# A causal mask of attention scores: mask products on TensorE replaced by affine selections on GpSimd

## The chip, the cores and the metric

The kernel runs on one core of a Trainium2 chip. The metric is the device time of one execution in microseconds, the median of several. Engines are named as the profile names them: PE (TensorE, matrix products) with PEld (its weight loads), DVE (VectorE), ACT (ScalarE), POOL (GpSimd) and SP (the queue that issues most transfers). Each engine works through its own queue in order and waits on semaphores that others raise.

## The reference

Four layers work on 8 sequences of 128 tokens and 128 channels; each is a cross attention and a feed-forward block, added through a gate. The feed-forward block of the first layer begins with a latent attention over each sequence of its own, and that alone is causal:

```python
scores = jnp.einsum('bqhd,bkhd->bhqk', qq, kk) * scale
causal = jnp.tril(jnp.ones((S, S), dtype=bool))
scores = jnp.where(causal[None, None], scores, jnp.finfo(scores.dtype).min)
probs = jax.nn.softmax(scores, axis=-1)
y = jnp.einsum('bhqk,bkhd->bqhd', probs, v).reshape(B, S, H)
```

There are 16 heads of 8 channels, half of them rotated by position (rope). A mixture of experts follows.

## The kernel before

All attention is written as a stream of *steps*, one for each sequence and attention map. The first stream has 24: steps 0 to 15 are the first layer's cross attention (two maps for each sequence, `L0X`), steps 16 to 23 the latent attention (`MLA`), one for each of the 8 sequences. The code of each engine runs over *slots* (`slots_of`); slot t holds the second half of step t (`me`), the first half of step t + 1 (`nx`), the end of step t - 1 (`old`) or t - 2, and in turn the projections of a pair of sequences further ahead (`front` in odd slots, `back` and `norm` in even ones). The order in a slot is written out by hand for each engine and is the same whenever the engine runs.

A step handles the 16 heads in 4 groups of 4. The first half (`scores`, L829) makes scores of a group with queries on the partitions and takes row maxima on DVE. The maxima are transposed (`transpose_max`), copied by ACT and DVE and stand ready as rows. The second half (`shifted`, L848) makes the scores again, now with keys on the partitions, minus the maxima, in a bank of 128x512; ACT takes the exponentials into `probs[:, g, :]` (L1264); `values` (L865) multiplies them with the padded values, one column of which is 1 and so gives the sum. PE's order in a slot is: scores 0, shifted 0, scores 1, shifted 1, (projections), scores 2, shifted 2, scores 3, (projections), values 0 and 1, the transpose of an earlier output, shifted 3, `transpose_max`, an output projection, values 2 and 3. Then the next slot begins with its scores 0.

A masked layer puts one more product ahead of each score product: `masked` (L825) multiplies the identity with a table of zeros and large negative numbers (bf16, repeated for the 4 heads) and so starts the bank's sum. For `MLA` the table is `causal_b`, with one half for each of the two orientations; 8 steps of 4 groups give 32 mask products in `scores` and 32 in `shifted`.

POOL does small work in the same slots: roots for the norm ahead (`input_roots`), padded values of step t + 1 (`pad_values`, L579), the head norm of the first layer's second maps (`head_norm`, `head_scale`: o_mix, o_sq, a power over 128x16, o_n; for the last time in slot 16, for step 15), and for a pair of latent sequences ahead the rope sums (`rope_sums`, L572; the second needs DVE's second rotation, which DVE does after the maxima of the slot are ready) and the low parts of the split numbers (`low_parts`, L565), which need ACT's high parts; ACT makes those after it has copied the products of the slot's values (`products`, L1201). PE's key products of the next slot (L795) wait for the low parts. The latter two are done in the odd slots 13, 15, 17 and 19.

Of the kernel before, what the change touches and what calls it, by code (L numbers as in the profile page):

```python
# [38 lines left out]
BF16 = mybir.dt.bfloat16  # L39
I32 = mybir.dt.int32  # L40
ALU = mybir.AluOpType
# [121 lines left out]
def flamingo(nc, a, out):  # L163
    ctx = ExitStack()
    with ctx:
# [32 lines left out]
        causal_b = sb("causal_b", [P, 2, P], BF16)  # L198
# [148 lines left out]
        sh_ready, exp_done, pv_ready = sem("sh_ready"), sem("exp_done"), sem("pv_ready")  # L347
# [180 lines left out]
        def _(pool):  # L528
# [4 lines left out]

            pool.memset(neg_half[:, :], -0.5).then_inc(set_pool, 1)
# [32 lines left out]
            def rope_sums(u):  # L567

                for which in range(2):
                    pool.wait_ge(rope_done, 2 * (u.k - MLA_K) + which + 1)  # L570
                    wait(pool, (qhi_ready, khi_ready)[which], u.n if which == 0 else u.k)
                    pool.tensor_tensor(qk_f[:, which, :, :], rope_t[:, which, 0, :, :], rope_t[:, which, 1, :, :], ALU.add).then_inc(rope_sum, 1)  # L572

# [26 lines left out]
            def attention(stream):  # L600
                for slot in slots_of(stream):
# [10 lines left out]
                    if slot.nx and slot.nx.u.fresh:  # L612
                        pad_values(slot.nx)
                    if slot.old and slot.old.u.layer is L0X and slot.old.u.m == 1:
                        head_norm(slot.old)
                        head_scale(slot.old)
                    if slot.front and slot.front.layer is MLA:
                        rope_sums(slot.front)
                        low_parts(slot.front)
# [86 lines left out]
        def _(pe):  # L706
# [112 lines left out]
            def mask_of(q, transposed):  # L819
                if q.u.layer is MLA:  # L820
                    return causal_b[:, transposed:transposed + 1, :].broadcast_to([P, NG, P])
                m = mask_t if transposed else mask_b
                return m[:, q.b:q.b + 1, :].broadcast_to([P, NG, P])
# [24 lines left out]
            def shifted(q, g):  # L848
# [7 lines left out]
                dst, mask = SHIFT[g % 2], q.u.layer.mask  # L856
# [7 lines left out]
            def values(q, g):  # L864
# [4 lines left out]
                pe.wait_ge(exp_done, NG * q.s + g + 1)  # L869
                for j in range(QUAD):  # L870
                    m = pe.matmul(PV[32 * j:32 * j + 32, g * P:(g + 1) * P], v_pad[:, q.e, QUAD * g + j, :],  # L871
                                  probs[:, g, j * P:(j + 1) * P], start=True, stop=True)
# [531 lines left out]
        def _(dve):  # L1404
# [513 lines left out]
            def chores(t):  # L1918
# [17 lines left out]
                if t == 5:  # L1936
                    dve.wait_ge(ld_const, 16 * 2)
                    dve.tensor_scalar(before_b[:, :], const[:, 2, :], 0.0, None, ALU.is_lt)
                    dve.tensor_copy(causal_b[:, :, :], const[:, 1:3, :]).then_inc(set_dve, 1)
# [132 lines left out]
```

## Time and profile before

| | us |
|---|---|
| median of 3 runs | 747.08 |
| lowest, highest | 747.01, 748.76 |
| the profiled execution | 746.52 |
| its span, first to last instruction | 744.6 |
| PE busy | 535.4 |
| DVE busy | 356.3 |
| ACT busy | 247.3 |
| POOL busy | 169.1 |

The profiled execution took 1.92 us more than its span. The latent slots 16 to 23 lie from 148.44 to 222.40 us of the span; slot 16 begins at 148.44, 17 at 160.07, 18 at 172.30, 19 at 181.94, 20 at 190.95, 21 at 202.11, 22 at 209.18 and 23 at 216.37 (a slot is taken from the first mask product of its scores). Products on PE overlap, so the lengths of their rows add up to more than the time; what one takes of PE is the distance between starts, or its piece in the chain of waits. "Idle before" is the time for which an engine stood before an instruction, with the one that released it.

### The profile page before, as it was taken

The numbers are of one execution on the slowest core, as the hardware profiler recorded it, in microseconds if no ns is written. First come the engines' busy times: TensorE is split into PE (matmuls) and PEld (weight loads), VectorE is DVE, ScalarE is ACT, GpSimd is POOL, SyncE is SP. The second block draws the span as 40 slices with busy tenths as digits, with TensorE's granted clock in tenths as the row PEclk, the third lists the DMA queues.
The fourth block names the chain that finished last, engine by engine and source line by source line (L and its number), as shares of the span: only waits on it lengthen the run. The fifth ranks groups of instructions, "written<-read, shape, count | busy, mean of one in ns | idle before, by whom it ended". The sixth has DMA issues, their size and how long they took to land.

```text
span 744.6 us, 12384 instructions
## 1 busy us (share of the span) xinstructions
PE 535.4 (72%) x4169; PEld 365.9 (49%) x4169; DVE 356.3 (48%) x1039; ACT 247.3 (33%) x497; POOL 169.1 (23%) x218
## 2 busy tenths in 40 slices
PE   3899999898994995799623772799957122069991
PEld 2566666665653563566423661566632121037661
DVE  4567677666433665666530112455542656012432
ACT  2356655444452221365401220255434100022220
POOL 3106415351102000100125661100000100713332
PEclk9999999999995997799955996599977555569996
DMA  7221221222210114332004573222200000124423
GB/s 213 57 68 44 62 67 43 53 57 57 52 43 0 30 47 194 72 76 68 15 12 157 183 207 123 58 58 57 58 2 0 0 0 1 52 66 127 122 87 99
DMA packets 72421, 51.85 MB, mean 70 GB/s; under 512 B 8992, under 2 KB 65440, under 8 KB 72368
## 3 DMA queue, kind: packets, MB, share of 16 engines
q1 hardware_dynamic: 66432, 38.04, 19.6%
q0 software_dynamic: 4176, 11.93, 5.0%
q10 hardware_dynamic: 1760, 1.19, 0.6%
q8 instruction: 31, 0.51, 0.3%
q14 instruction: 22, 0.18, 0.1%
HBM read 23.85 MB, written 8.41 MB: 43 GB/s over the span
## 4 chain that ended last, share of the span: by engine, by line
PE 59%; DVE 11%; issue 8%; POOL 7%; DMA 7%; ACT 5%; SPq 1%; DVEq 0%; POOLq 0%; ACTq 0%
PE bank L842 6%; PE bank L859 6%; PE bank L861 5%; PE bank L871 4%; PE bank L1116 4%; PE bank L827 4%; PE bank L988 3%; PE bank L795 3%; PE bank L796 3%; PE bank L883 3%; PE bank L1126 2%; PE bank L996 2%; POOL slot_rows L685 2%; ACT q_st L1250 2%; PE bank L976 1%
## 5 line engine op out<-in xcount | busy, mean ns | idle before, releaser
L1264 ACT ACTIVATE probs<-bank 128x512 f32<-128x512 f32 x160 | 95.5, 597 | 103.4 <-PE bank L861 102.2
L1496 DVE TENSOR_REDUCE neg_max<-bank 128x4 f32<-128x512 f32 x160 | 107.4, 686 | 28.5 <-PE bank L842 26.9
L842 PE MATMUL bank<-k_blk,q_st 128*128 128x512 f32 x160 | 85.9, 542 | 4.3 <-DMA k_blk<-k_st 1.3
L859 PE MATMUL bank<-q_blk,k_st 128*128 128x512 f32 x160 | 81.5, 510 | 0.7 <-DVE max_t L1502 0.6
L861 PE MATMUL bank<-max_t,selm 128*128 128x128 bf16 x640 | 65.3, 226 | 0.0
L871 PE MATMUL bank<-probs,v_pad 128*32 128x128 f32 x1280 | 59.5, 282 | 4.3 <-ACT probs L1264 4.2
L861 PEld LDWEIGHTS bank<-max_t,selm 128*128 128x128 bf16 x640 | 37.3, 100 | 38.5 <-issue 37.9
L795 PE MATMUL bank<-qk_hi,sel 128*128 128x256 f32 x144 | 45.3, 335 | 13.9 <-DVE qk_lo L1482 8.0
L579 POOL COPY v_pad<-v_st 128x128 f32<-128x128 f32 x32 | 11.5, 360 | 139.2 <-PE bank L871 130.7
L1116 PE MATMUL bank<-kv,w_all 128*128 128x320 f32 x128 | 40.7, 464 | 1.8 <-DVE hid L1854 1.0
L871 PEld LDWEIGHTS bank<-probs,v_pad 128*32 128x32 f32 x1280 | 27.6, 108 | 28.6 <-ACT probs L1264 14.6
L796 PE MATMUL bank<-qk_lo,sel 128*128 128x256 f32 x144 | 41.6, 309 | 0.0
L795 PEld LDWEIGHTS bank<-qk_hi,sel 128*128 128x128 f32 x144 | 31.0, 215 | 19.1 <-issue 18.9
L553 POOL TENSOR_TENSOR rstd<-ve,neg_half 128x2 f32<-128x2 f32 x12 | 8.4, 701 | 128.9 <-DVE ve L1426 128.9
L842 PEld LDWEIGHTS bank<-k_blk,q_st 128*128 128x128 f32 x160 | 32.4, 203 | 10.7 <-ACT q_st L1250 6.3
L859 PEld LDWEIGHTS bank<-q_blk,k_st 128*128 128x128 f32 x160 | 32.1, 200 | 8.2 <-issue 4.3
L1502 DVE TENSOR_TENSOR max_t<-bank,max_t 16x128 bf16<-16x128 f32 x40 | 11.2, 280 | 51.9 <-ACT max_t L1270 51.5
L695 POOL DMA_INDIRECT token_sums<-x_in,token_of x24 | 22.5, 939 | 57.8 <-DVE x_in L1835 52.9
L988 PE MATMUL bank<-x_t,w_all 128*128 128x512 f32 x64 | 32.0, 628 | 0.0
L796 PEld LDWEIGHTS bank<-qk_lo,sel 128*128 128x128 f32 x144 | 31.6, 219 | 0.8
L1116 PEld LDWEIGHTS bank<-kv,w_all 128*128 128x128 f32 x128 | 23.7, 198 | 14.8 <-DVE hid L1854 4.8
L1382 ACT ACTIVATE kv<-bank 128x320 f32<-128x320 f32 x8 | 3.5, 437 | 78.3 <-PE bank L1107 78.3
(307 smaller groups left out, 1032.1 us busy)
## 6 DMA issues: line engine op xcount, KB each, us to landing
q_blk<-q_st SPq DMA_DIRECT2D x160, 64.0 KB, 2.0
k_blk<-k_st SPq DMA_DIRECT2D x128, 64.0 KB, 2.0
w_all<-in_g SPq DMA_DIRECT2D x8, 256.0 KB, 2.9
w_all<-in_u SPq DMA_DIRECT2D x8, 256.0 KB, 3.1
w_all<-in_d SPq DMA_DIRECT2D x8, 256.0 KB, 2.8
slot_rows<-acc SPq DMA_DIRECT2D x1, 1440.0 KB, 7.5
token_sums<-acc SPq DMA_DIRECT2D x1, 1216.0 KB, 10.0
x_slot<-slot_rows SPq DMA_DIRECT2D x16, 72.0 KB, 2.1
```

The costliest lines, as they stand in the source:

```text
L695: pool.indirect_dma_start(token_sums, bass.IndirectOffsetOnAxis(ap=token_of[0:n, p, t:t + 1], axis=0), y_slot[0:n, p, t, :], None).then_in ...
L795: pe.matmul(cut, sel[:, 2 * which * NG + g, :], pair(qk_hi[:, which, :, :]), start=True, stop=False)
L796: m = pe.matmul(cut, sel[:, (2 * which + 1) * NG + g, :], pair(qk_lo[:, which, :, :]), start=False, stop=True)
L827: pe.matmul(dst[:, :].rearrange("p (g k) -> p g k", g=NG), ident_b[:, :], mask_of(q, transposed), start=True, stop=False, skip_group_check ...
L842: pe.matmul(dst[:, :], q_st[:, q.e, g, :], k_blk[:, q.e, g, :], start=not mask, stop=True, skip_group_check=True).then_inc(s_ready, 1)
L859: pe.matmul(dst[:, :], k_st[:, q.u.k % 2, q.e, g, :], q_blk[:, q.e, g, :], start=not mask, stop=False, skip_group_check=True)
L861: m = pe.matmul(dst[:, j * P:(j + 1) * P], selm[:, QUAD * g + j, :], max_t[:, q.e, :], start=False, stop=True, skip_group_check=True)
L871: m = pe.matmul(PV[32 * j:32 * j + 32, g * P:(g + 1) * P], v_pad[:, q.e, QUAD * g + j, :], probs[:, g, j * P:(j + 1) * P], start=True, sto ...
L988: m = pe.matmul(bank[2 * c + th][:, :], w_up[:, p, c, 0:P], x_t[:, th * HALF:(th + 1) * HALF], start=True, stop=True)
L1116: m = pe.matmul(bank[2 * c + k % 2][:, 0:CAP], w_up[:, p, c, f], x_slot_t[:, p, :], start=True, stop=True)
L1264: act.activation(probs[:, g, :], SHIFT[g % 2][:, :], ACT.Exp, scale=q.u.layer.scale).then_inc(exp_done, 1)
L1496: dve.tensor_reduce(neg_max[:, q.e, QUAD * g:QUAD * (g + 1)], SCORE[g % 2][:, :].rearrange("p (h k) -> p h k", h=QUAD), AX_X, ALU.max, neg ...
```

## The change

In `shifted`, the mask product is left out for the latent attention (it stays for the masked cross attention `L2X`, and in `scores` for both). The exponentials of later keys are now taken as they come, and a new function on POOL, `drop_future`, sets them to zero in `probs`, in place, by one affine selection over a group's 128x512 elements: an element stays where query minus key is not negative. `values` waits for it as well, by the semaphore `dropped`. The mask table loses its transposed half.

```diff
+            def drop_future(q, g):
+
+                pool.wait_ge(exp_done, NG * q.s + g + 1)
+                heads = probs[:, g, :].rearrange("p (j q) -> p j q", j=QUAD)
+                pool.affine_select(heads, heads, [[0, QUAD], [1, P]], ALU.is_ge, zero, base=0, channel_multiplier=-1).then_inc(dropped, 1)
...
+                    causal = slot.me and slot.me.u.layer is MLA
+                    if causal:
+                        drop_future(slot.me, 0)
+                        drop_future(slot.me, 1)
                     if slot.old and slot.old.u.layer is L0X and slot.old.u.m == 1:
                         head_norm(slot.old)
                         head_scale(slot.old)
+                    if causal:
+                        drop_future(slot.me, 2)
                     if slot.front and slot.front.layer is MLA:
                         rope_sums(slot.front)
+                    if causal:
+                        drop_future(slot.me, 3)
+                    if slot.front and slot.front.layer is MLA:
                         low_parts(slot.front)
...
-                dst, mask = SHIFT[g % 2], q.u.layer.mask
+                dst, mask = SHIFT[g % 2], q.u.layer is L2X
...
                 pe.wait_ge(exp_done, NG * q.s + g + 1)
+                if q.u.layer is MLA:
+                    pe.wait_ge(dropped, NG * (q.s - 2 * FIRST[8].n) + g + 1)
...
-                dve.tensor_copy(causal_b[:, :, :], const[:, 1:3, :]).then_inc(set_dve, 1)
+                dve.tensor_copy(causal_b[:, :], const[:, 1, :]).then_inc(set_dve, 1)
```

On POOL the selections come to stand among the work of the slots. Before, slot 16 from its padded values on, and slot 17 (from the second COPY) with rope sums and low parts:

```order
L579 COPY v_pad<-v_st 128x16x8 [waits pv_ready,v_ready]
L586 TENSOR_TENSOR o_mix<-o_map 128x128 [waits on_ready,o_norm]
L588 TENSOR_TENSOR o_sq<-o_mix 128x128 [waits mixed]
L594 TENSOR_TENSOR h_rstd<-h_ve,neg_half 128x16 [waits hve_ready]
L597 TENSOR_TENSOR o_n<-o_mix,h_rstd 128x128 [waits ont_ps,hrstd_ready]
L579 COPY v_pad<-v_st 128x16x8 [waits pv_ready,v_ready]
L572 TENSOR_TENSOR qk_f<-rope_t 128x256 [waits qhi_ready,rope_done]
L572 TENSOR_TENSOR qk_f<-rope_t 128x256 [waits khi_ready,rope_done]
L565 TENSOR_TENSOR qk_lo<-qk_f,qk_hi 128x256 [waits qhi_ready,queries_ps,keys_ps]
L565 TENSOR_TENSOR qk_lo<-qk_f,qk_hi 128x256 [waits khi_ready]
```

After, the same stretch, up to the last selection of slot 17:

```order
L586 COPY v_pad<-v_st 128x16x8 [waits pv_ready,v_ready]
L579 AFFINE_SELECT probs<-probs 128x512 [waits exp_done] x2
L593 TENSOR_TENSOR o_mix<-o_map 128x128 [waits on_ready,o_norm]
L595 TENSOR_TENSOR o_sq<-o_mix 128x128 [waits mixed]
L601 TENSOR_TENSOR h_rstd<-h_ve,neg_half 128x16 [waits hve_ready]
L604 TENSOR_TENSOR o_n<-o_mix,h_rstd 128x128 [waits ont_ps,hrstd_ready]
L579 AFFINE_SELECT probs<-probs 128x512 [waits exp_done] x2
L586 COPY v_pad<-v_st 128x16x8 [waits pv_ready,v_ready]
L579 AFFINE_SELECT probs<-probs 128x512 [waits exp_done] x3
L573 TENSOR_TENSOR qk_f<-rope_t 128x256 [waits qhi_ready,rope_done]
L573 TENSOR_TENSOR qk_f<-rope_t 128x256 [waits khi_ready,rope_done]
L579 AFFINE_SELECT probs<-probs 128x512 [waits exp_done]
```

Two selections now stand ahead of the head norm of slot 16 and two behind it; in slot 17 the fourth stands behind both rope sums and ahead of the low parts.

On PE, the end of slot 22 before, from the transpose of an output (L891) on: mask product, shifted scores of group 3 (L859 and the maxima, L861), transpose of the maxima, output projection, values of groups 2 and 3 (L871):

```order
L891 MATMUL bank<-const,o_n 128x128 [waits o_norm]
L827 MATMUL bank<-causal_b,ident_b 128x512 [waits exp_done]
L859 MATMUL bank<-q_blk,k_st 128x512
L861 MATMUL bank<-max_t,selm 128x128 x4
L846 MATMUL bank<-const,neg_max 128x128 [waits max_done]
L899 MATMUL bank<-attw,o_nt 128x128 [waits ont_ready]
L871 MATMUL bank<-probs,v_pad 32x128 [waits exp_done]
L871 MATMUL bank<-probs,v_pad 32x128 x3
L871 MATMUL bank<-probs,v_pad 32x128 [waits exp_done]
L871 MATMUL bank<-probs,v_pad 32x128 x3
```

After, the same place:

```order
L909 MATMUL bank<-const,o_n 128x128 [waits o_norm]
L875 MATMUL bank<-q_blk,k_st 128x512 [waits exp_done]
L877 MATMUL bank<-max_t,selm 128x128 x4
L862 MATMUL bank<-const,neg_max 128x128 [waits max_done]
L917 MATMUL bank<-attw,o_nt 128x128 [waits ont_ready]
L889 MATMUL bank<-probs,v_pad 32x128 [waits dropped,exp_done]
L889 MATMUL bank<-probs,v_pad 32x128 x3
L889 MATMUL bank<-probs,v_pad 32x128 [waits dropped,exp_done]
L889 MATMUL bank<-probs,v_pad 32x128 x3
```

The mask product is gone, and each group of values waits for `dropped` beside the exponentials.

## Rows read from the trace of the kernel before

**Rows 1.** page, part 1: engine, busy us (share of span), instructions

```profile
PE 535.4 (72%) x4169; PEld 365.9 (49%) x4169; DVE 356.3 (48%) x1039; ACT 247.3 (33%) x497; POOL 169.1 (23%) x218
```

**Rows 2.** stretches of slots 16, 21: length, busy PE, PEld, DVE, ACT, POOL, clock

```profile
148.44:160.07 11.63, 9.81 (x96) 6.71 (x92) 7.54 (x26) 5.71 (x12) 7.03 (x11) 1.00 0.27 63
...
202.11:209.18 7.07, 7.07 (x72) 4.13 (x73) 3.96 (x9) 3.41 (x8) 0.30 (x1) 1.00 0.22 49
```

**Rows 3.** chain of waits in slot 21: start, length (us), engine, line

```profile
203.88 0.23 PE bank L827
```

**Rows 4.** groups by line and shape: busy us, mean ns; the mask products

```profile
L827 PE MATMUL bank<-causal_b,ident_b 128*128 128x512 bf16 x64 | 24.6, 384 | 0.3
```

**Rows 5.** the same view of POOL: elementwise operations by size

```profile
L579 POOL COPY v_pad<-v_st 128x128 f32<-128x128 f32 x32 | 11.5, 360 | 139.2 <-PE bank L871 130.7 <-DVE v_st L1457 6.8 <-DVE v_st L1460 1.8
...
L565 POOL TENSOR_TENSOR qk_lo<-qk_f,qk_hi 128x256 fp32r<-128x256 f32 x8 | 5.6, 725 | 1.4 <-ACT qk_hi L1232 1.4
...
L631 POOL TENSOR_TENSOR kv<-ctx_tok 128x1024 f32<-128x1024 f32 x1 | 1.9, 1892 | 0.0
```

**Rows 6.** timeline of POOL, slots 16 and 17: start, length, operation, [idle before]

```profile
155.44 0.29 POOL L579 COPY v_pad<-v_st 128x128 f32<-128x128 f32 x1
...
156.88 0.46 POOL L586 TENSOR_TENSOR o_mix<-o_map 128x128 f32<-128x128 f32 x1 [1.16 <-DVE o_map L1515]
...
158.48 2.94 POOL L594 TENSOR_TENSOR h_rstd<-h_ve,neg_half 128x16 f32<-128x16 f32 x1 [0.65 <-DVE h_ve L1527]
...
161.50 0.41 POOL L597 TENSOR_TENSOR o_n<-o_mix,h_rstd 128x128 f32<-128x128 f32 x1
...
169.54 0.72 POOL L572 TENSOR_TENSOR qk_f<-rope_t 128x256 f32<-128x256 f32 x1 [2.74 <-DVE rope_t L1466]
```

**Rows 7.** timeline of PE and its weight loads, ends of slots 16, 17

```profile
159.59 0.16 PEld L871 LDWEIGHTS bank<-probs,v_pad 128*32 128x32 f32 x8 [0.26 <-ACT probs L1264]
...
169.86 0.63 PE L883 MATMUL bank<-const,o_t 128*128 128x128 f32 x4 [1.10 <-DVE x L1543]
```

**Rows 8.** timelines of POOL and PE, slot 18

```profile
177.31 0.29 POOL L579 COPY v_pad<-v_st 128x128 f32<-128x128 f32 x1
...
179.18 0.64 PE L871 MATMUL bank<-probs,v_pad 128*32 128x128 f32 x16
...
181.45 0.16 PEld L871 LDWEIGHTS bank<-probs,v_pad 128*32 128x32 f32 x8 [0.26 <-ACT probs L1264]
```

**Rows 9.** timelines of ACT, POOL and PE, from slot 19 into 20

```profile
191.08 0.60 ACT L1201 ACTIVATE o_t<-bank 128x512 f32<-128x512 f32 x1 [0.40 <-PE bank L871]
...
191.80 0.73 POOL L572 TENSOR_TENSOR qk_f<-rope_t 128x256 f32<-128x256 f32 x1 [2.74 <-DVE rope_t L1466]
...
192.48 1.41 POOL L565 TENSOR_TENSOR qk_lo<-qk_f,qk_hi 128x256 fp32r<-128x256 f32 x2
...
194.03 0.36 PE L795 MATMUL bank<-qk_hi,sel 128*128 128x256 f32 x1 [1.31 <-POOL qk_lo L565]
```

**Rows 10.** timelines of ACT and the weight loads, end of slot 21

```profile
208.17 0.60 ACT L1264 ACTIVATE probs<-bank 128x512 f32<-128x512 f32 x1 [0.41 <-PE bank L861]
...
208.82 0.16 PEld L871 LDWEIGHTS bank<-probs,v_pad 128*32 128x32 f32 x8 [0.26 <-ACT probs L1264]
```

**Rows 11.** timelines of ACT and the weight loads, slot 23

```profile
217.27 1.29 ACT L1264 ACTIVATE probs<-bank 128x512 f32<-128x512 f32 x2 [0.27 <-PE bank L861]
...
221.25 0.16 PEld L871 LDWEIGHTS bank<-probs,v_pad 128*32 128x32 f32 x8 [0.32 <-ACT probs L1264]
```

**Rows 12.** PE's timeline at 131.82; stretches: length, PE busy, granted clock, DMA

```profile
131.82 0.36 PE L795 MATMUL bank<-qk_hi,sel 128*128 128x256 f32 x1 [1.83 <-POOL qk_lo L565]
...
132.00:133.00 1.00, 1.00 (x7) 0.60 0.00 0
...
133.00:134.00 1.00, 1.00 (x6) 0.50 0.07 16
...
135.00:136.00 1.00, 1.00 (x7) 0.69 0.29 66
```

More of the change, by code:

```diff
@@ L197, in flamingo @@
         ident_b = sb("ident_b", [P, P], BF16)
-        causal_b = sb("causal_b", [P, 2, P], BF16)
+        causal_b = sb("causal_b", [P, P], BF16)
         ones_b = sb("ones_b", [P, P], BF16)
@@ L346, in flamingo @@
         s_ready, max_done, max_ps, max_hi, max_ready = sem("s_ready"), sem("max_done"), sem("max_ps"), sem("max_hi"), sem("max_ready")
-        sh_ready, exp_done, pv_ready = sem("sh_ready"), sem("exp_done"), sem("pv_ready")
+        sh_ready, exp_done, pv_ready, dropped = sem("sh_ready"), sem("exp_done"), sem("pv_ready"), sem("dropped")
         ot_ready, o_ps, o_norm = sem("ot_ready"), sem("o_ps"), sem("o_norm")
@@ L532, in inverse_root @@
                 pool.tensor_tensor(rstd[:, 0:n], ve[:, 0:n], neg_half[:, 0:n], ALU.pow).then_inc(rstd_ready, 1)
+            zero = pool.to_reg(0.0)
             pool.memset(neg_half[:, :], -0.5).then_inc(set_pool, 1)
@@ L820, in mask_of @@
                 if q.u.layer is MLA:
-                    return causal_b[:, transposed:transposed + 1, :].broadcast_to([P, NG, P])
+                    return causal_b[:, :].unsqueeze(1).broadcast_to([P, NG, P])
                 m = mask_t if transposed else mask_b
```

## The prediction

> **What bounds the kernel now.** I read the page first: PE is busy for 535.4 us of a span of 744.6 [rows 1]. The change touches only the eight latent slots, so I then read the view by stretches there: slot 21 lasts 7.07 us and PE is busy for all of them, while POOL has 0.30 us of work; in slot 16 PE is busy 9.81 of 11.63 us and POOL 7.03 [rows 2]. The chain of waits says the same from the other side: in slot 21 the pieces are PE products, and a mask product takes 0.23 us of it [rows 3]. A product's own row is longer, 384 ns in the mean over 64 [rows 4], but products overlap; what PE gives back when one goes is its piece of the chain. So the latent slots are bound by PE's queue, in order, and POOL has room in its busy time. Whether it has room at the right moments is the question.
>
> **What is removed.** 32 mask products (8 slots of 4 groups) at 0.23 us: 0.92 us a slot, 7.4 us in all. The group-0 mask of slots 16 and 20 is worth nothing, since PE stands behind it anyway until POOL's low parts arrive (1.31 us in slot 20 [rows 9]; the same place in slot 16). The narrower copy of the mask table on DVE happens once, far ahead of its use: nothing.
>
> **What is added: the price of one select.** No row shows an affine selection. It reads one 128x512 f32 tile and writes it in place. From below: the COPY of 128x128 takes 360 ns in the mean, but one of its 32 is an outlier and the usual ones take 0.29 us [rows 5, 8]; if most of that grows with the columns, a bare copy of 512 would be about 0.57 us (an estimate: 0.2 fixed and 0.73 ns a column). From above: the two-tensor subtraction of 128x256 takes 725 ns, so 512 columns cost 1.35 us with a little taken off for the start. Between them the product of a tile with itself, 1.89 us for 1024 columns, gives 0.95 for half [rows 5]. I take 0.95, because a select also does arithmetic for each element but has one tile to fetch.
>
> The Trainium skill, "GPSIMD Engine Reference", sections 4.1 and 7, speaks against the move: ordinary elementwise work belongs on VectorE, and bodies that compare and select run at 1.03 to 2.03 cycles an element at 1.2 GHz. By it a select would be 0.44 to 0.87 us, an estimate from that page, and the sum below would end at about 755 to 760.5 us; no row here shows the operation.
>
> **What the wait costs in a plain slot.** The products with the values of group g now wait for the exponentials and for select g. Groups 0 to 2 have other PE work ahead of them; group 3 has not. In slot 21 its exponentials end at 208.77 and its weight load follows at 208.82 [rows 10]. Now POOL comes between: a hand-off to it, 0.95, and a hand-off back. POOL to PE takes 0.14 (low parts end at 193.89, PE goes on at 194.03 [rows 9]); I take the same for ScalarE to POOL. So group 3 is late by 0.95 + 0.28 - 0.05 = 1.18, and everything of the next slot is queued behind it on PE. Against the 0.92 gained, and some 0.1 that PE idled there before, slots 21 and 22 each end 0.15 later. The gain is given back by this alone.
>
> **Slot 16, where POOL's own order bites.** The last map of the first layer still has its head norm to do there, and selects 2 and 3 stand behind it. Today: padded values end at 155.73, o_mix starts at 156.88, the power takes 2.94 us, o_n ends at 161.91 [rows 6]. With the change: selects 0 and 1 from 155.75 to 157.65, so the head norm starts 0.77 later and ends at 162.68; selects 2 and 3 end at 164.58; PE's group 3 can start at 164.72, where it started at 159.59 [rows 7]. Slot 17 begins 5.1 us late. All of it is a wait at the end of the slot, with the gained masks inside it.
>
> **Slots 17 and 19, where select 3 stands behind the rope sums.** The second rope sum needs the rotation on DVE, which follows the maxima of this same slot. In slot 17 it ran from 169.54 to 170.26 [rows 6]. Shifted by 5.1 and brought forward by 0.92 it ends at 174.45; the select at 175.4; PE's group 3 runs from 175.55 to 175.85, and the transposes that began at 169.86 [rows 7] come next: the shift is 6.0, 0.9 more. In slot 19 (entered at 6.75, below) the second rope sum, which ended at 192.53 [rows 9], ends at 198.35; select at 199.3; products of group 3 until 199.75; then the copy of the products on ScalarE (at 191.08 before), 0.5 later the two high parts, POOL's two low parts (1.41 for both), and the key products, formerly at 194.03 [rows 9], at 202.45. The shift is 8.4.
>
> **Slots 18, 20 and 23.** In slot 18 POOL has roots and padded values first, until 177.60 [rows 8]; shifted by 5.8 that is 183.4, selects 0 and 1 end at 184.35 and 185.3, and group 1 of the values, due at 179.45 + 5.3, waits 0.7. With group 3's 1.18, minus 0.92 and 0.2 of idle that was there before the next slot: 0.75, the shift is 6.75. Slot 20: three masks worth 0.69, 1.18 paid, 0.2 of old idle: 0.3, so 8.7. With slots 21 and 22: 9.0. Slot 23 has no next scores to fill PE. Its first two exponentials end back to back [rows 11], selects 0 and 1 queue, group 1 is 0.55 late, and group 3, at 221.25 today [rows 11], pays its 1.18 on top; with the last mask off, 1.5 net. The shift at the end is 10.5 us. The work behind is serial (residual, norm, router), so it is all passed on.
>
> **The clock.** PE idles 4.5 us in slot 16 (from the end of its output product, about 159.2, to select 2), and 3.1 us in each of slots 17 and 19. The trace shows what that can do: after 1.83 us without work before 131.82 the granted clock, 1.00 until then, was 0.60, 0.50, 0.50 and 0.69 in the four microseconds from 132, that is for the most part at the 1.2 GHz level [rows 12]: 1.7 us of work lost. Three such falls are 5.1; part lies in the slots' other waits, so I count 4. Bounds: 0 (idle of 1.31 us before the key products of slot 20 passed without a fall) and 6.8 (the long idle of slot 16 counted twice).
>
> **The sum.** The profiled execution took 746.52 us around its span of 744.6; the median is 747.08, 0.56 above. 746.52 + 10.5 + 4 = 761.0, and 761.6 against the median. About thirteen selects lie on the path (4 in slot 16, 1 or 2 in 17 to 22, 3 in 23), so 0.57 us for one takes 4.9 off, 1.35 adds 5.2. Ends: 747.1 + 10.5 - 4.9 + 0 = 752.7 and 747.1 + 10.5 + 5.2 + 6.8 = 769.6.
>
> **The rivals.** (1) The clock holds: 757.6. For it: two idles of over a microsecond in this stretch passed at 1.00. Against: the new ones are twice as long as the one that fell. (2) The select is a slow program of some 2 us. For it: POOL's power takes 2.94 us for 16 columns [rows 6]; nothing against but that copies and products are quick. Then thirteen selects add 13.7, and four of them, 8 us, are more than slot 21's 7.07, some 3 more: 778. (3) The other side, faster: a mask product is worth its whole row of 0.38 and the load of its weights of 0.1, not 0.23, so 32 give 15.4, 8.0 more than counted. With a select at 0.57 and no fall of the clock, 747.1 + 10.5 - 4.9 - 8.0 = 744.7. It decides only where a select is under about 0.75 us. Against: the chain has these products at 0.23 each, and slot 21 has no idle that they could hide [rows 2, 3]. (4) No change: a select costs as little as the 128-column copy, 0.29, and the clock holds: 10.5 - 13 x 0.66 = 1.9 over, 749.0. Even then slots 16, 17 and 19 wait for POOL's order. That the change does not do what it says is excluded: in its order of instructions 32 products are gone from PE and 32 selects stand on POOL.
>
> **How the numbers follow.** Forecast 0.61; clock holds 0.20; slow select 0.10; faster 0.05; no change 0.04. From 752.5 to 770 the range takes in the forecast and rival 1 with the bounds of both prices and leaves out the others. A measurement of this kernel tells 0.3% (2.2 us) from no change: slower 0.91, same 0.04, faster 0.05.
>
> **What would show it.** In the profile after: 32 selects with a mean near 0.95; PE waiting for them, by far the longest in slot 16 (some 4.5 us before group 2), then about 3 us in slots 17 and 19 and about 1 us in the others; o_n in slot 16 ending under 1 us later than now; slot 21 about as long as today's 7.07, slots 16 and 17 together some 6 us longer; the clock at 0.5 behind the three long waits. A slot 21 well under 7 us, or a slot 16 whose values don't wait for POOL, would prove the sum wrong.

## The result, and the profile after

The changed kernel took 756.19 us in the median of 6 runs (754.20 to 758.60), beside 747.05 of the kernel before on the same chips (745.03 to 748.76). The ratio is 1.0128, with a 95% interval from 1.0103 to 1.0153: slower by 9.1 us. The profiled execution took 757.73, 1.93 of it outside a span of 755.8.

The page of the kernel after, part 1, answers to [rows 1]:

```profile
PE 538.1 (71%) x4137; PEld 371.2 (49%) x4137; DVE 356.9 (47%) x1039; ACT 247.0 (33%) x497; POOL 189.0 (25%) x250
```

POOL has 19.9 us more to do and PE 2.7 more, though 32 products are gone: at a lower clock each row of PE is longer. The groups by line, POOL, answer to [rows 5] and give the price that no row of before had:

```profile
L579 POOL TENSOR_SCALAR_AFFINE_SELECT probs<-probs 128x512 f32<-128x512 f32 x32 | 20.1, 635 | 23.3 <-ACT probs L1282 23.2
```

The waits of PE between 148 and 236 us (engine, tile and line; us in total, times, longest):

```profile
PE bank L889 <- POOL probs L579: 12.3, 9, 3.2
PE bank L811 <- POOL qk_lo L566: 2.0, 1, 2.0
```

The table by stretches (start and end, its length, busy time of PE, PEld, DVE, ACT and POOL, granted clock, DMA share, GB/s) answers to [rows 2]. Before, slots 16 to 23 lasted 11.63, 12.23, 9.64, 9.01, 11.16, 7.07, 7.19 and 6.03 us (up to the last transposes of values), all at a clock of 1.00. The first eight rows are the slots after, the last four lie within them:

```profile
148.59:164.75 16.16, 10.80 (x92) 7.90 (x89) 8.40 (x28) 5.70 (x12) 11.10 (x16) 0.87 0.28 63
164.75:179.06 14.31, 10.65 (x85) 7.24 (x82) 5.24 (x10) 5.25 (x12) 5.17 (x9) 0.86 0.10 23
179.06:190.88 11.82, 11.08 (x89) 8.51 (x87) 7.46 (x25) 4.48 (x9) 4.19 (x7) 0.77 0.15 35
190.88:201.83 10.95, 8.34 (x83) 5.85 (x80) 5.14 (x11) 3.88 (x8) 4.23 (x7) 0.98 0.26 60
201.83:212.82 10.99, 10.25 (x92) 7.33 (x89) 4.67 (x10) 5.58 (x12) 4.13 (x7) 0.86 0.20 46
212.82:219.79 6.97, 6.23 (x72) 4.06 (x69) 3.85 (x9) 3.41 (x7) 2.83 (x5) 1.00 0.25 56
219.79:226.76 6.97, 6.22 (x73) 4.06 (x69) 3.79 (x8) 3.41 (x7) 2.83 (x5) 1.00 0.32 85
226.76:233.33 6.57, 4.92 (x63) 3.04 (x59) 0.84 (x3) 3.79 (x7) 2.49 (x4) 1.00 0.01 4
...
154.00:157.00 3.00, 3.00 (x15) 2.33 (x14) 2.08 (x9) 0.42 (x1) 2.41 (x4) 0.50 0.29 66
164.00:167.00 3.00, 2.84 (x18) 1.78 (x18) 0.69 (x1) 0.89 (x2) 0.31 (x2) 0.50 0.21 49
178.00:184.00 6.00, 5.63 (x23) 4.36 (x23) 2.20 (x7) 1.42 (x4) 1.41 (x2) 0.50 0.00 0
202.00:204.00 2.00, 2.00 (x9) 1.26 (x8) 0.69 (x1) 1.36 (x4) 0.99 (x2) 0.50 0.03 8
```

Two things are to be seen. The loss is made in slots 16 to 19; slots 21 and 22, where POOL has only the selects and one copy, are a little shorter than before. And slot 18, where PE waits for POOL only 0.74 us, is 2.2 us longer, at a clock of 0.77: part of the loss is not waiting.

POOL's timeline in slots 16 and 17, and one select of slot 21 (start, length, operation, [idle before]), answers to [rows 6]:

```profile
155.81 1.23 POOL L579 TENSOR_SCALAR_AFFINE_SELECT probs<-probs 128x512 f32<-128x512 f32 x2
157.01 0.45 POOL L593 TENSOR_TENSOR o_mix<-o_map 128x128 f32<-128x128 f32 x1
...
159.41 2.94 POOL L601 TENSOR_TENSOR h_rstd<-h_ve,neg_half 128x16 f32<-128x16 f32 x1 [1.47 <-DVE h_ve L1545]
162.43 0.41 POOL L604 TENSOR_TENSOR o_n<-o_mix,h_rstd 128x128 f32<-128x128 f32 x1
162.79 1.23 POOL L579 TENSOR_SCALAR_AFFINE_SELECT probs<-probs 128x512 f32<-128x512 f32 x2
...
171.24 0.73 POOL L573 TENSOR_TENSOR qk_f<-rope_t 128x256 f32<-128x256 f32 x1 [0.79 <-DVE rope_t L1484]
174.48 0.72 POOL L573 TENSOR_TENSOR qk_f<-rope_t 128x256 f32<-128x256 f32 x1 [2.52 <-DVE rope_t L1484]
175.16 0.63 POOL L579 TENSOR_SCALAR_AFFINE_SELECT probs<-probs 128x512 f32<-128x512 f32 x1
...
218.65 0.64 POOL L579 TENSOR_SCALAR_AFFINE_SELECT probs<-probs 128x512 f32<-128x512 f32 x1 [1.12 <-ACT probs L1282]
```

The head norm stands between selects 1 and 2 in slot 16, with a wait for DVE and a power of 2.94 us; in slot 17 select 3 starts when the second rope sum is done, 1.9 us after its exponentials (172.63 to 173.23). On PE, the key products of slot 16, the values that wait for selects, and two transposes of the maxima for later use; this answers to [rows 7] and [rows 9]:

```profile
152.12 0.36 PE L811 MATMUL bank<-qk_hi,sel 128*128 128x256 f32 x1 [1.98 <-POOL qk_lo L566]
...
163.58 0.43 PE L889 MATMUL bank<-probs,v_pad 128*32 128x128 f32 x8 [3.22 <-POOL probs L579]
...
175.94 0.43 PE L889 MATMUL bank<-probs,v_pad 128*32 128x128 f32 x8 [2.61 <-POOL probs L579]
...
190.53 0.43 PE L889 MATMUL bank<-probs,v_pad 128*32 128x128 f32 x8 [0.74 <-POOL probs L579]
...
201.31 0.58 PE L889 MATMUL bank<-probs,v_pad 128*32 128x128 f32 x8 [2.61 <-POOL probs L579]
...
217.79 0.28 PE L862 MATMUL bank<-const,neg_max 128*128 128x128 f32 x1
...
219.43 0.42 PE L889 MATMUL bank<-probs,v_pad 128*32 128x128 f32 x8 [0.74 <-POOL probs L579]
...
224.76 0.28 PE L862 MATMUL bank<-const,neg_max 128*128 128x128 f32 x1
```

The waits are 3.22 us in slot 16, 2.61 in slots 17 and 19, 0.74 in slot 18 and in plain slots. The end of slot 21 shows the detour of group 3 in single steps; ACT's timeline has its exponentials:

```profile
217.99 0.60 ACT L1282 ACTIVATE probs<-bank 128x512 f32<-128x512 f32 x1 [0.19 <-PE bank L877]
```

They end at 218.59; the select starts 0.06 later (218.65, above) and ends at 219.29; PE goes on at 219.43, 0.14 later. Before, PE followed such exponentials after 0.05 [rows 10].

The last four rows of the table by stretches are where the clock stood at 0.50, its 1.2 GHz level: behind the waits of slots 16, 17 and 19, and, first of all, from 154, with no wait for a select ahead, only the 1.98 us before the key products of slot 16 (152.12).

### The profile page after: what moved, and what is told of

Its sections match the earlier page's. It is cut to its first block, busy times and chain, and to the rows that moved or that the text cites. A ratio compares the mean times of both kernels' runs of the same rounds, so it can differ in the third digit from the quotient of the medians.

```text
span 755.8 us, 12385 instructions
## 1 busy us (share of the span) xinstructions
PE 538.1 (71%) x4137; PEld 371.2 (49%) x4137; DVE 356.9 (47%) x1039; ACT 247.0 (33%) x497; POOL 189.0 (25%) x250
## 4 chain that ended last, share of the span: by engine, by line
PE 58%; DVE 11%; POOL 8%; issue 8%; DMA 7%; ACT 6%; SPq 1%; DVEq 0%; POOLq 0%; ACTq 0%
PE bank L858 6%; PE bank L875 6%; PE bank L877 5%; PE bank L889 5%; PE bank L1134 4%; PE bank L843 3%; PE bank L811 3%; PE bank L1006 3%; PE bank L812 3%; PE bank L901 3%; PE bank L1144 2%; PE bank L1014 2%; POOL slot_rows L701 2%; DMA tile_sums<-x_in,token_of 2%; PE bank L994 1%
## 5 line engine op out<-in xcount | busy, mean ns | idle before, releaser
L858 PE MATMUL bank<-k_blk,q_st 128*128 128x512 f32 x160 | 89.8, 567 | 3.9 <-DMA k_blk<-k_st 1.3
L875 PE MATMUL bank<-q_blk,k_st 128*128 128x512 f32 x160 | 77.6, 485 | 0.7 <-DVE max_t L1520 0.6
L858 PEld LDWEIGHTS bank<-k_blk,q_st 128*128 128x128 f32 x160 | 33.9, 213 | 10.5 <-ACT q_st L1268 6.3
L1520 DVE TENSOR_TENSOR max_t<-bank,max_t 16x128 bf16<-16x128 f32 x40 | 11.2, 280 | 51.3 <-ACT max_t L1288 50.8
L1219 ACT ACTIVATE o_t<-bank 128x512 f32<-128x512 f32 x40 | 23.9, 597 | 23.1 <-PE bank L889 19.4
```

The lines of the kernel that those rows point to most:

```text
L858: pe.matmul(dst[:, :], q_st[:, q.e, g, :], k_blk[:, q.e, g, :], start=not mask, stop=True, skip_group_check=True).then_inc(s_ready, 1)
L875: pe.matmul(dst[:, :], k_st[:, q.u.k % 2, q.e, g, :], q_blk[:, q.e, g, :], start=not mask, stop=False, skip_group_check=True)
L1219: act.activation(o_t[:, :], PV[:, :], ACT.Copy).then_inc(ot_ready, 1)
```

## The experiments

The theory: the loss is where the selects stand in POOL's order, the detour of group 3, and the clock that falls behind long waits; a mask product was worth its 0.23 us. Rivals: selects disturb other engines; masks are worth something else; the clock falls by itself.

**What the products were worth, and what the selects cost.** The change taken apart: products out with nothing in their place, and products kept with selects on top.

```diff
-                if q.u.layer is MLA:
-                    pe.wait_ge(dropped, NG * (q.s - 2 * FIRST[8].n) + g + 1)
...
-                    if causal:
-                        drop_future(slot.me, 3)
```

(The other three selects of a slot are left out in the same way.)

> The changed kernel without its selects and without the wait for them: neither a mask product nor a select masks the latent attention's shifted scores, so later keys take part in its output, and what follows (the router too) works on other numbers; the time is read at the last transposes of the eight slots, which end their serial work, and not only from the whole. It measures what the 32 mask products alone were worth. My theory (a product is worth its 0.23 us on the chain): those transposes start at 222.40 - 7.4 = 215.0 us of the span, and the whole is near 739.7. Rival (a product is worth its whole row and its weight load, 0.48): 207, whole 732. Rival (products are covered by other waits): 222, whole 747.

```diff
-                dst, mask = SHIFT[g % 2], q.u.layer is L2X
+                dst, mask = SHIFT[g % 2], q.u.layer.mask
```

> The changed kernel with its mask products put back: selects and waits stay, so the scores are masked twice. It measures the price of selects and waits alone. My theory: the masks of groups 2 and 3 in slot 16 and of group 3 in slots 17 and 19 hide in the waits for GpSimd, the group-0 masks of slots 16 and 20 were hidden before, so 26 products x 0.23 = 6.0 us come on top of 756.2: 762.2. Rival (all of the masks hide, since TensorE waits for GpSimd anyway; then the products' removal brought nothing here): 756 to 757. Rival (masks worth 0.48): 768.

The first kernel leaves out the masking of these scores and so works on other numbers behind them; it took 741.49 us, 0.992 of before (0.9892 to 0.9947), where 739.7 was expected. With both: 761.62, 1.0221 (1.0188 to 1.0255). A plain slot is best read from one transpose of the maxima to the next, here that of slots 21 and 22 on PE's timeline. The kernel before, the one without masks and the one with both follow (the changed kernel's stand above, at 217.79 and 224.76). The first two also show the transpose of slot 16, and the second the last output transposes, which stood at 222.40 before:

```profile
158.74 0.28 PE L846 MATMUL bank<-const,neg_max 128*128 128x128 f32 x1
...
207.97 0.28 PE L846 MATMUL bank<-const,neg_max 128*128 128x128 f32 x1
...
215.06 0.28 PE L846 MATMUL bank<-const,neg_max 128*128 128x128 f32 x1
```

```profile
159.86 0.28 PE L855 MATMUL bank<-const,neg_max 128*128 128x128 f32 x1
...
205.42 0.28 PE L855 MATMUL bank<-const,neg_max 128*128 128x128 f32 x1
...
211.59 0.28 PE L855 MATMUL bank<-const,neg_max 128*128 128x128 f32 x1
...
218.22 0.66 PE L892 MATMUL bank<-const,o_t 128*128 128x128 f32 x4 [0.72 <-ACT o_t L1210]
```

```profile
220.12 0.28 PE L862 MATMUL bank<-const,neg_max 128*128 128x128 f32 x1
...
228.00 0.28 PE L862 MATMUL bank<-const,neg_max 128*128 128x128 f32 x1
```

7.09, 6.17 and 7.88 us, and 6.97 in the changed kernel. Four masks are worth 0.92 without selects and 0.91 with them, four times 0.23 (one slot earlier 0.81 and 0.90). The selects of a plain slot cost 0.8. For all eight slots the expectation missed: the last output transposes come at 218.22, and 215.0 was expected. From the transpose of the maxima in slot 16 to those last transposes it takes 58.36 us (before 63.66), 5.3 less; but slot 16, from transpose to transpose, is 0.92 longer, and there the clock fell (below). So in this trace the masks gave 4.4 where the forecast had 7.4. The second kernel came out as expected (762.2).

**POOL's order.** Selects placed earlier and nothing else: in slot 16 ahead of the power, in slots 17 and 19 between the rope sums; then each alone.

```diff
                     if merge:
                         head_norm(slot.old)
-                        head_scale(slot.old)
                     if causal:
                         drop_future(slot.me, 2)
                     if slot.front and slot.front.layer is MLA:
-                        rope_sums(slot.front)
+                        rope_sums(slot.front, 0)
                     if causal:
                         drop_future(slot.me, 3)
+                    if merge:
+                        head_scale(slot.old)
                     if slot.front and slot.front.layer is MLA:
+                        rope_sums(slot.front, 1)
```

(`merge` is the condition of the head norm in the listing)

> The changed kernel with the selects placed earlier in GpSimd's order and nothing else: in slot 16 selects 2 and 3 between the head norm's sum of squares and its power, in slots 17 and 19 select 3 between the two rope sums. My theory (the loss is in GpSimd's order): the three long waits for selects (3.2, 2.6, 2.6 us) shrink to about 0.75 us, as in slots 18 and 21; each slot then pays 0.73 and gains 0.92 less some idle: 745 to 747, no slower than the kernel before, and 9 to 11 us faster than the changed kernel. Rival (GpSimd's elementwise traffic itself slows VectorE or ScalarE, or the hand-off costs this much wherever it stands): 753 to 756. Rival (the clock falls at the start of slot 16 whatever GpSimd's order): 748 to 749.

748.32 us, 1.0013 of before (0.9995 to 1.0032): nearly all of the loss is gone. It is still above the expected 745 to 747 and lies where the rival with a fall of the clock in slot 16 had put it; in the trace the clock does fall there, to 0.50 for some 3 us from 152. The edit also did more than its expectation says. The head norm of slot 15 obeys the same lines, and its power now stood between the rope sums, ahead of the low parts, for which the key products of slot 16 wait. PE stood there longer than in the changed kernel:

```profile
151.86 0.55 PE L815 MATMUL bank<-qk_hi,sel 128*128 128x256 f32 x1 [2.53 <-POOL qk_lo L566]
```

Then each alone. Slot 16 alone is the same edit with `rope_sums(slot.front)` in one piece again and ahead of select 3. For the rope sums alone the head norm stays as in the changed kernel:

```diff
                     if slot.front and slot.front.layer is MLA:
-                        rope_sums(slot.front)
+                        rope_sums(slot.front, 0)
                     if causal:
                         drop_future(slot.me, 3)
                     if slot.front and slot.front.layer is MLA:
+                        rope_sums(slot.front, 1)
```

> The changed kernel with the selects placed earlier in slot 16 alone (2 and 3 ahead of the power); in slots 17 and 19 select 3 stays behind the rope sums. My theory (the orders are separate prices): the wait of 3.2 us in slot 16 shrinks to 0.8 and the fall of the clock behind it (163.9 to 167.8 in the changed kernel) is gone, the waits of 2.6 us in slots 17 and 19 stay: 2.4 + 1.4 off 756.2, so about 752.4. Rival (slot 16 is covered by what follows, and the loss comes from the rope sums): 755 to 756. Rival (slot 16 is all of it, since the later waits only inherit its lateness): 748 to 749.

> The changed kernel with select 3 between the two rope sums in slots 17 and 19 alone; in slot 16 selects 2 and 3 stay behind the head norm. My theory: the two waits of 2.6 us shrink to 0.75, 3.7 us, and the falls behind them are shorter or gone, 1 to 2.5 us: 750 to 751.5. Rival (all of it comes from slot 16): 755 to 756.

The rope sums' order alone gave 753.30, 1.0097 (1.0074 to 1.0120), less of a gain than the expected 750 to 751.5. Its waits at group 3 in slots 17 and 19 are 0.75 as expected; slot 16's stays, with a fall of the clock behind it. The other one gave 755.49, 1.0136 (1.0113 to 1.0158), and missed the expected 752.4; its trace has the side effect in full:

```profile
153.83 0.55 PE L813 MATMUL bank<-qk_hi,sel 128*128 128x256 f32 x1 [4.90 <-POOL qk_lo L566]
```

4.90 us, 2.9 more than the 1.98 of the changed kernel: what slot 16 won at its end it had lost at its start. So it was done again, with slot 15 left as it was (where the head norm runs in a latent slot, selects 2 and 3 are not repeated at their old places):

```diff
                     if slot.old and slot.old.u.layer is L0X and slot.old.u.m == 1:
                         head_norm(slot.old)
+                        if causal:
+                            drop_future(slot.me, 2)
+                            drop_future(slot.me, 3)
                         head_scale(slot.old)
```

> Slot 16 alone once more: selects 2 and 3 ahead of the power there, the rope sums' order as in the changed kernel, and slot 15 left as it was. (The kernel with slot 16 only, and the one with both orders, had also moved the power behind the rope sums in slot 15, and TensorE's idle ahead of the key products in slot 16 grew to 4.90 and 2.53 us.) My theory: that idle is 1.98 again and the time is the 752.4 expected there. Rival (slot 16's order is worth little by itself, and the 755.5 stands): 755 to 756.

753.04 us, 1.0071 (1.0047 to 1.0094), near the expected 752.4, and the trace has what was meant, the changed kernel's idle and a short wait at group 3:

```profile
151.63 0.36 PE L814 MATMUL bank<-qk_hi,sel 128*128 128x256 f32 x1 [1.98 <-POOL qk_lo L566]
...
161.04 0.42 PE L892 MATMUL bank<-probs,v_pad 128*32 128x128 f32 x8 [0.82 <-POOL probs L579]
```

Against 1.0128 of the changed kernel, slot 16's order is worth 0.57% and the rope sums' 0.31%, 4.3 and 2.3 us; with these intervals the second is not clear of nothing by the whole time. In the traces both are plain, in one execution each: from the transpose of the maxima in slot 15 to the last output transposes it takes 85.94 us in the changed kernel, 81.87 with slot 16's order and 80.73 with the rope sums'.

**Traffic alone.** The kernel before with its masks, and 32 selects on a tile that nobody uses there:

```diff
+                pool.wait_ge(exp_done, NG * q.s + g + 1)
+                wait(pool, dropped, NG * (q.s - 2 * FIRST[8].n) + g)
+                heads = x_slot[:, :, :, :].rearrange("p a b c -> p (a b c)")[:, 0:QUAD * P].rearrange("p (j q) -> p j q", j=QUAD)
+                pool.affine_select(heads, heads, [[0, QUAD], [1, P]], ALU.is_ge, zero, base=0, channel_multiplier=-1).then_inc(dropped, 1)
```

> The kernel before with its mask products, and with 32 selects at the places of the changed kernel, after the same exponentials, but on a tile of zeros that nothing else reads or writes there; no engine waits for them. It measures what GpSimd's traffic and its longer queue do by themselves. My theory (the waits of TensorE for the selects are the whole price): 747 to 747.5. Rival (contention: selects slow VectorE's or ScalarE's work on the path): 750 or more, with longer rows of the maxima (0.68 us) or of the exponentials (0.60 us).

748.03 us, 1.0004 (0.9985 to 1.0024). Exponentials and maxima between 147 and 224 us, in the groups by line, take 597 and 686 ns in the mean; in the kernel before they take 596 and 685:

```profile
L580 POOL TENSOR_SCALAR_AFFINE_SELECT x_slot<-x_slot 128x512 f32<-128x512 f32 x32 | 20.4, 638 | 23.0 <-ACT probs L1281 22.1
L1281 ACT ACTIVATE probs<-bank 128x512 f32<-128x512 f32 x32 | 19.1, 597 | 18.7 <-PE bank L878 18.3
L1513 DVE TENSOR_REDUCE neg_max<-bank 128x4 f32<-128x512 f32 x28 | 19.0, 686 | 5.2 <-PE bank L859 5.2
```

So selects that PE does not wait for cost nothing that the whole time shows, and they lengthen neither the maxima nor the exponentials: that rival is out. What the trace does show is POOL's queue: select 3 of slot 19 runs ahead of the low parts, and PE stands 1.91 us ahead of the key products of slot 20 (193.37) where it stood 1.31 [rows 9].

**How many selects lie on the path.** Every select done twice:

```diff
+                pool.wait_ge(dropped, 2 * (NG * (q.s - 2 * FIRST[8].n) + g) + 1)
+                pool.affine_select(heads, heads, [[0, QUAD], [1, P]], ALU.is_ge, zero, base=0, channel_multiplier=-1).then_inc(dropped, 1)
```

> The changed kernel with every select done twice in a row (the second changes nothing), so that a select costs 1.27 us and not 0.63. It tests how many selects lie on the path. My forecast counted about thirteen: 13 x 0.64 = 8.3, so 764.5 against 756.2 (clock as in the changed kernel). Rival (only group 3's select is on the path, eight in all): 761.3. Rival (POOL has room, selects are covered): 757. A longer wait of group 3 in slots 18, 20 to 22 (0.74 to about 1.4 us) may let the clock fall there too: then 768 or more.

769.35 us, 1.0299 (1.0278 to 1.0320): 13.2 over the changed kernel, and not 8.3. PE at the end of slot 20 and in slot 21:

```profile
221.72 0.43 PE L891 MATMUL bank<-probs,v_pad 128*32 128x128 f32 x8 [1.45 <-POOL probs L581]
...
226.65 0.43 PE L891 MATMUL bank<-probs,v_pad 128*32 128x128 f32 x8 [0.40 <-POOL probs L581]
```

Group 3 waits 1.45 where it waited 0.74, and group 1, which did not wait, now waits 0.40, since POOL's selects queue behind each other. From one transpose of the maxima to the next a slot takes 8.27, 1.30 more: two selects, not one. The waits in slots 16, 17 and 19 grow to 4.69, 3.32 and 3.32, and the granted clock by microsecond stays at 0.5 behind them for some 7, 10 and 6 us, where the changed kernel has 4, 7 and 3. The added loss goes with longer waits and longer stretches at half the clock, and the two shares are not separated here. So the count of thirteen is not confirmed: in a plain slot the second select adds two prices, not one.

**The detour of group 3, and the clock in slot 16.** Group 3 keeps its product, groups 0 to 2 have selects:

```diff
-                dst, mask = SHIFT[g % 2], q.u.layer is L2X
+                dst, mask = SHIFT[g % 2], q.u.layer is L2X or (q.u.layer is MLA and g == 3)
...
-                if q.u.layer is MLA:
-                    pe.wait_ge(dropped, NG * (q.s - 2 * FIRST[8].n) + g + 1)
+                if q.u.layer is MLA and g < 3:
+                    pe.wait_ge(dropped, 3 * (q.s - 2 * FIRST[8].n) + g + 1)
```

(and select 2 of slot 16 ahead of the power)

> Groups 0 to 2 masked by selects as in the changed kernel, with select 2 of slot 16 ahead of the power; group 3 keeps its mask product and has neither a select nor a wait for one. My theory: group 3's hand-off through GpSimd is the only price that a well placed select pays, so this keeps three masks a slot, 24 x 0.23 = 5.5 us less two of group 0 that were hidden: 742, faster than both kernels. Rival (a select costs something at groups 0 to 2 too, by contention or by the clock): 746 to 750. Rival (the masks are worth nothing): 747.

744.35 us, 0.9972 (0.9949 to 0.9995). That is faster than before, by less than the expected 742. The next one keeps group 0 of slots 16 and 20 as well:

```diff
+            def kept(q, g):
+
+                return q.u.layer is MLA and (g == 3 or g == 0 and (q.s - 2 * FIRST[8].n) % 4 == 0)
...
-                dst, mask = SHIFT[g % 2], q.u.layer is L2X or (q.u.layer is MLA and g == 3)
+                dst, mask = SHIFT[g % 2], q.u.layer is L2X or kept(q, g)
```

> As the kernel with three selects, but group 0 of slots 16 and 20 keeps its mask product too and has no select. In the changed kernel, and in every kernel run so far that took this product out, TensorE stands 1.98 to 2.53 us in slot 16 ahead of the key products (1.76 in the kernel before and in the one with masks and selects, which have the product), and there the granted clock falls to 0.5 for some 3 us. My theory (the product, worth nothing in time, kept that idle short enough): the idle is 1.76 again, the clock stays at 1.00 in slot 16, and the whole is 1.3 us under the kernel with three selects: near 743.0. Rival (the fall has another cause, or is chance): the clock falls in slot 16 all the same, 744.4.

742.99 us, 0.9962 (0.9947 to 0.9977), as expected: the fastest of the kernels that do the whole masking, 0.4% under the kernel before. The key products of slot 16, and the stretch from 151 to 158 us in the view by stretches, for the one with three selects and the one that keeps the first:

```profile
151.84 0.36 PE L811 MATMUL bank<-qk_hi,sel 128*128 128x256 f32 x1 [2.00 <-POOL qk_lo L566]
```

```profile
151.00:158.00 7.00, 6.17 (x37) 5.27 (x38) 3.76 (x13) 2.05 (x5) 4.30 (x9) 0.76 0.16 37
```

```profile
151.16 0.35 PE L816 MATMUL bank<-qk_hi,sel 128*128 128x256 f32 x1 [1.76 <-POOL qk_lo L566]
```

```profile
151.00:158.00 7.00, 6.84 (x64) 5.39 (x64) 5.10 (x17) 2.73 (x6) 3.63 (x8) 1.00 0.25 57
```

With the product PE stands 1.76 us and the clock stays at 1.00; without it PE comes there 0.23 earlier, stands 2.00, and the clock is 0.76 over these seven microseconds. From the key products to the next transpose of the maxima it then took 7.90 us (151.84 to 159.74) and with it 6.47 (to 157.63): 1.4 us between these two traces, where the product had been hidden. The whole times do not tell the two kernels apart: 0.9972 and 0.9962, with overlapping intervals.

Again selects for group 3, in the good order, with those two products kept:

```diff
-                return q.u.layer is MLA and (g == 3 or g == 0 and (q.s - 2 * FIRST[8].n) % 4 == 0)
+                return q.u.layer is MLA and g == 0 and (q.s - 2 * FIRST[8].n) % 4 == 0
...
                     if merge:
                         head_norm(slot.old)
                     if causal:
                         drop_future(slot.me, 2)
+                        if merge:
+                            drop_future(slot.me, 3)
                     if merge:
                         head_scale(slot.old)
```

> All selects of the changed kernel, well placed (slot 16 ahead of the power, slots 17 and 19 between the rope sums, slot 15 left as it was), except that group 0 of slots 16 and 20 keeps its product. Against the three-select kernel that keeps those two as well (743.0), only group 3 differs. My theory: group 3's detour costs 0.75 and saves 0.23, 0.5 a slot, hidden in slot 17 where TensorE waits for the residual anyway: 743.0 + 3.3 = 746.3, at most 1 us under the kernel before. Rival (group 3's select pays off too once the clock holds): 742 or less. Rival (a loss remains for some other reason): 748 or more.

747.06 us, 0.9995 (0.9970 to 1.0019). Its plain slots are the 6.97 us of the changed kernel, group 3 waits 0.74 or 0.75 in each, as here in slot 16, and the clock is 1.00 through all of them:

```profile
160.82 0.42 PE L905 MATMUL bank<-probs,v_pad 128*32 128x128 f32 x8 [0.74 <-POOL probs L583]
```

So 30 selects, well placed, bring nothing that can be measured, and 22 without group 3 bring 0.4%. By the ratios 0.33% or 2.5 us lie between them, by the medians 4.1; 3.3 us had been expected.

Last, the kernel before with one single product replaced:

```diff
+            def swapped(q, g):
+
+                return q.u.layer is MLA and g == 0 and q.s == 2 * FIRST[8].n
...
-                dst, mask = SHIFT[g % 2], q.u.layer.mask
+                dst, mask = SHIFT[g % 2], q.u.layer.mask and not swapped(q, g)
```

> The kernel before, with one single mask product, group 0 of slot 16, replaced by a select. By my forecast that product was worth nothing, since TensorE waits behind it. My theory now: TensorE's idle ahead of the key products grows from 1.76 to 1.98 us, the granted clock falls to 0.5 for some 3 us there, and the kernel gets slower by 1.4: 748.4. Rival (the fall needs more than that, the other 31 changes among it): the clock stays at 1.00 and the time is 747.0.

751.15 us, 1.0049 (1.0028 to 1.0070), which is more than either theory said. The trace does not show the reason: its execution, the fastest of the twelve with 745.79, has the idle of 1.98 and a clock of 1.00:

```profile
152.13 0.36 PE L810 MATMUL bank<-qk_hi,sel 128*128 128x256 f32 x1 [1.98 <-POOL qk_lo L566]
```

```profile
151.00:158.00 7.00, 5.87 (x56) 4.65 (x56) 4.15 (x13) 2.89 (x6) 3.71 (x7) 1.00 0.19 44
```

An idle of 1.98 thus does not always bring the fall. At this place, over all traces, the clock fell in none of the five kernels with 1.76 or 1.77 us, in five of the seven with 1.98 to 2.00, and in both with 2.53 and 4.90. But the length of the idle alone does not decide it: ahead of the key products of slot 14, at 131 to 133 us, PE stands 1.83 or 1.84 us in all fourteen traces, and there the clock fell in thirteen, all but that of the kernel with its selects aside. So that the missing product brought the fall in slot 16 is likely, and not shown. Of the 4.3 us by which this kernel is slower some 1.3 lie outside the span, 3.2 us here against 1.9 in the other kernels. The granted clock of a whole execution is on record: 0.852 in the traced one and in one more (747.63 us), 0.843 to 0.848 in the other ten, beside 0.848 in the median of the kernel before. That tells of more time at the lower level, but not where; the cause stays open.

## Why the prediction was right, and where it was wrong

The direction, the place and the range held: 9.1 us slower, where 14.5 had been forecast with a range from 5 to 23. The step that failed most is **the price of one select**: 0.95 us was taken, half of a product of 1024 columns, between a copy and a two-tensor operation, and it is 0.634, close to the copy's bound of 0.57. With the forecast's thirteen on the path, 0.316 less is 4.1 us, and the forecast's own sum becomes 757.5, against 756.2. By the Trainium skill, "GPSIMD Engine Reference", section 7, a select would have been 0.44 to 0.87 us, an estimate from that page, and the end 755 to 760.5. The trace agrees with the price, 0.634; the end of 756.2 lies in that range too, but with a share for the clock that was too small.

The rest fits partly by luck. Point by point:

- **A mask is worth 0.23 us of PE's chain**: right, 0.91 to 0.92 for four between the transposes of slots 21 and 22, 0.81 to 0.90 one slot earlier. In slots 17 to 23 it was 5.3 in all, not the 6.2 of seven slots at 0.92 without group 0 of slot 20, and slot 16 won nothing.
- **Group 0 of slot 16 is worth nothing**: in most traces it was below nothing. Its product kept PE's idle at 1.76 us; without it the clock fell in five of the seven traces with 1.98 to 2.00 us, the changed kernel's among them, at 1.4 us. In slot 20, in the kernel with three selects, the idle grew from 1.31 to 1.56 and nothing fell.
- **A plain slot ends 0.15 later**: it ends 0.10 to 0.22 earlier (6.97 against 7.07 and 7.19), as the cheaper select has it: 0.64 and 0.20 for two hand-offs, where 0.95 and 0.28 had been taken.
- **Slot 16, 5.1 us**: the mechanism as told, the wait at group 2, o_n 0.93 later (under 1 forecast), the wait 3.2 and not 4.5. Slot 17 began 4.5 late (4.7, less the 0.15 by which this trace is late at slot 16): four cheaper selects take 1.3 off, but from 154 to 157 the clock stood at 0.50, and DVE's share of the head norm came 0.93 later than before (159.41, [rows 6]).
- **Slots 17 and 19**: select 3 behind the second rope sum, as told, 2.6 us each and not 3.1. The shift after slot 17 was 6.6 (6.0 forecast), at the key products of slot 20 10.4 (8.4), at the end 10.8 (10.5), but with the clock's share in it. The forecast led this shift through POOL's low parts; in the trace PE does not wait for them in slot 20, since at half the clock it comes there later.
- **Slots 18 and 23**: in slot 18 group 1 was to wait 0.7 and waits for nothing; the slot is 2.2 longer and not 0.75, by the clock. Slot 23 is 0.5 longer and not 1.5: PE stands 0.16 ahead of group 1 where 0.55 had been taken, and each select costs less.
- **The clock, 4 us**: too little, and the count wrong. Four falls, not three. The well placed kernel, which has 30 of the selects and no fall in these slots, gives the price of each from the same stretch: 1.4 in slot 16 (key products to the transpose of the maxima, 7.69 against 6.26), 1.3 in slot 17 (values of group 3 to that transpose, 8.27 against 6.97), 2.7 from slot 17 into 18 (output transposes to output transposes, 7.93 against 5.26) and 0.3 in slot 20: 5.7, from one trace each. Without it the shift is 5.1, where the forecast's 10.5, less the 4.1 for the cheaper select, has 6.4.

So two errors stood against each other: selects 4.1 too dear, the clock 1.7 too cheap; 14.5 - 4.1 + 1.7 is 12.1, the two profiled executions lie 11.2 apart and the medians 9.1. The traced execution of the changed kernel, 757.73, is one of its longer ones (754.20 to 758.60). The rival with a steady clock came closest in number (757.6) and is out all the same: the clock fell, oftener than counted. The slow select (778, for about 2 us) and no change (749.0, for 0.29) are out by the row of the select, 0.635. The faster rival is out since the mask is worth 0.23; that the same selects can bring a gain if one of four stays on PE was not among the rivals.

## What to carry to other kernels

Work that is taken from the bound engine and given to an idle one is not free by the idle engine's busy share: what counts is where it stands in that engine's queue, and whether the bound engine has other work while it waits. Give away only the pieces that have cover (here three groups of four, 0.4% faster than before), and keep the last one, whose result is wanted at once. Whether it also pays to keep a piece that only fills a stall rests here on traces and not on the time. An instruction with no price in the trace was here closer to its nearest kin (one tile in, one tile out) than to the middle between all.

## What was not expected of the hardware

- An affine selection over 128x512 f32 in place takes 634 ns on POOL in the median, 637 on another tile: 1.24 ns a column. A copy of 128 columns takes 0.29 us [rows 8].
- Selects left the maxima on DVE and the exponentials on ACT alone: 32 of them beside the same work change the first from 685 to 686 ns and the second from 596 to 597.
- Where 0.23 us of hidden work was off PE ahead of the stall in slot 16, the granted clock went to 0.5, the 1.2 GHz level, in five of the seven traces in which PE stood 1.98 to 2.00 us there, and in none with 1.76 or 1.77; such a fall cost 1.4 us. The idle of 1.98 passed at 1.00 in two kernels, and 1.83 us in slot 14 brought the fall in thirteen.
- At the end of slot 21 ScalarE's hand-off to POOL took 0.06 us and POOL's to PE 0.14.
